# Context attention: the causal mask is added to the diagonal block by VectorE instead of by TensorE

## What was changed

VectorE adds the mask of unit k+1 in place in PSUM, ahead of the normalisation of unit k. The maximum waits for a semaphore of this addition instead of that of the scores. The product with the identity and the bf16 copy of the mask are gone. (The hunks that only drop `identb` from the arguments are left out.)

```diff
@@ -1424,7 +1424,6 @@
         tables = st.sb("tables", [P, 4, TT, DH])
         norm_rows = st.sb("norm_rows", [P, 4, DH])
         late = st.sb("late", [P, P])
-        lateb = st.sb("lateb", [P, P], BF16)
         prob = st.sb("prob", [P, 2, MEM + T])
         pT = [st.sb("pT0", [P, KT, T]), st.sb("pT1", [P, KT, T])]
         memT = pT[0][:, 0:HC, :]
@@ -1455,7 +1454,7 @@
         qk_moved = st.sem("qk_moved")
         rms_q = st.sem("rms_q")
         scale_ready = st.sem("scale_ready")
-        scores = st.sem("scores")
+        scores, masked = st.sem("scores"), st.sem("masked")
         tops = st.sem("tops")
         exps = st.sem("exps")
         normed = st.sem("normed")
@@ -1622,10 +1621,7 @@
                     pe.matmul(ps[:, 2 * (k % 2), :], q, kT[:, h // HG, 0:MEM], start=True, stop=True)
                     own = ps[:, 2 * (k % 2) + 1, :]
                     pe.matmul(own[:, 0:(i + 1) * P], q, kT[:, h // HG, MEM:MEM + (i + 1) * P],
-                              start=True, stop=False, skip_group_check=True)
-
-                    pe.matmul(own[:, i * P:(i + 1) * P], identb, lateb[:, :], start=False, stop=True,
-                              skip_group_check=True).then_inc(scores, 1)
+                              start=True, stop=True).then_inc(scores, 1)
 
                 def turn(k):
                     h, i = units[k]
@@ -1678,7 +1674,6 @@
         def _(dve):
             own = Chain(dve, v_own, 211)
             dve.wait_ge(tables_in, 49)
-            dve.tensor_copy(lateb[:, :], late[:, :])
             for a in range(4):
 
                 last = dve.tensor_tensor(tables[:, a, :, :], ln.xn[:, a % 2, :].rearrange("p (i d) -> p i d", i=TT),
@@ -1723,10 +1718,16 @@
                                   rk[:, j % 2, :].rearrange("p (a o) -> p a o", o=1).to_broadcast([P, 4, DH]),
                                   ALU.mult).then_inc(rope_done, 1)
 
+            def mask(b, k):
+                i = units[k][1]
+                own_block = ps[:, 2 * (k % 2) + 1, i * P:(i + 1) * P]
+                dve.wait_ge(scores, 1 + NU * b + k + 1)
+                dve.tensor_tensor(own_block, own_block, late[:, :], ALU.add).then_inc(masked, 1)
+
             def maximum(b, k):
                 h, i = units[k]
                 w = MEM + (i + 1) * P
-                dve.wait_ge(scores, 1 + NU * b + k + 1)
+                dve.wait_ge(masked, 1 + NU * b + k + 1)
                 own.inc(dve.tensor_reduce(top[:, k % 2:k % 2 + 1],
                                           ps[:, 2 * (k % 2):2 * (k % 2) + 2, :].rearrange("p a n -> p (a n)")[:, 0:w],
                                           AX.X, ALU.max))
@@ -1759,8 +1760,11 @@
                 own.wait()
                 own.inc(dve.tensor_scalar(q_scale[:, :, :], q_scale[:, :, :], SCALE, None, ALU.mult))
                 own.wait()
+                mask(b, 0)
                 maximum(b, 0)
                 for k in range(NU):
+                    if k + 1 < NU:
+                        mask(b, k + 1)
                     normalise(b, k)
                     if k + 1 < NU:
                         maximum(b, k + 1)
```

More of the change, by code:

```diff
@@ L1407, in attention_inputs, with context_attention @@
     }
-def context_attention(nc, ps, ident, identb, eps, eps6, x_in, x_out, dram):
+def context_attention(nc, ps, ident, eps, eps6, x_in, x_out, dram):
     SCALE = float(DH) ** -0.5
@@ L2529, in build @@
             elif s == "E":
-                context_attention(nc, ps, ident, identb, eps, eps6, at, to, dram)
+                context_attention(nc, ps, ident, eps, eps6, at, to, dram)
             elif s == "F":
```

## The computation

```python
def _L1_xattn_ref(x, h_ctx_kv, wq, wk, wv, wo, wk_ctx, wv_ctx, q_norm_w, k_norm_w):
    ...
    k_full = jnp.concatenate([k_ctx, k], axis=1)
    v_full = jnp.concatenate([v_ctx, v], axis=1)
    ...
    causal = jnp.where(j > i, -jnp.inf, 0.0).astype(x.dtype)
    mask = jnp.concatenate([jnp.zeros((L, T), x.dtype), causal], axis=1)
    scale = 1.0 / np.sqrt(HEAD_DIM)
    scores = jnp.einsum('blhd,bmhd->bhlm', q, k_full) * scale + mask
    probs = jax.nn.softmax(scores, axis=-1)
    out = jnp.einsum('bhlm,bmhd->blhd', probs, v_full)
    out = out.reshape(B, L, NUM_HEADS * HEAD_DIM)
    return out @ wo
```

## Baseline

| | |
|---|---|
| median of three runs | 5511.71 us |
| the profiled execution: its own time / its span | 5512.31 us / 5510.5 us |
| TensorE matmul busy | 4357.4 us (79%) |
| VectorE busy | 2880.8 us (52%) |
| ScalarE busy | 1864.4 us (34%) |
| GpSimd busy | 1538.6 us (28%) |
| mask product, line 1627 | 256 instructions, 0.22 us each |
| maximum, line 1730 | 261.4 us busy in 256 instructions |

### Profiler output for the unedited kernel

How to read it: one execution, slowest core, us unless ns; L and a number is a source line. 1 busy time by engine, 2 the same in 40 slices (tenths; PEclk the granted TensorE clock), 3 DMA queues, 4 the chain that set the end, 5 groups by cost and what they waited for, 6 DMA issues and landing times. The chain is left out here.

```text
span 5510.5 us, 52457 instructions
## 1 busy us (share of the span) xinstructions
PE 4357.4 (79%) x14017; PEld 2225.6 (40%) x14032; DVE 2880.8 (52%) x4215; ACT 1864.4 (34%) x3158; POOL 1538.6 (28%) x1188
## 2 busy tenths in 40 slices
PE   5647434567778676769999999999995589999996
PEld 2323212222223232234544554554553455555553
DVE  6773388568495775945535534544544362222222
ACT  2322256343342433324524533533541002222221
POOL 0000000068292874910000000000000076665663
PEclk8879767789899898989999999999996599999998
DMA  1003301210101001030010001000003028888876
GB/s 47 30 8 124 147 8 38 86 62 16 69 0 45 40 15 69 0 121 23 1 39 23 1 27 36 1 24 31 1 1 138 0 77 198 199 202 202 195 140 158
DMA packets 163481, 363.76 MB, mean 66 GB/s; under 512 B 12016, under 2 KB 47472, under 8 KB 156016
## 3 DMA queue, kind: packets, MB, share of 16 engines
q1 hardware_dynamic: 120304, 261.05, 13.9%
q0 software_dynamic: 43008, 100.69, 9.4%
HBM read 272.57 MB, written 89.13 MB: 66 GB/s over the span
## 5 line engine op out<-in xcount | busy, mean ns | idle before, releaser
L1279 PE MATMUL ps<-mb_ring,ident 128*128 128x512 f32 x1024 | 538.2, 674 | 323.1 <-POOL mb_ring L1168 283.5
L1923 POOL TENSOR_SCALAR rt_at_row<-rt_count,rt_slot_row 128x128 f32<-128x128 f32 x128 | 83.2, 667 | 2038.5 <-DVE rt_entry L2162 2036.8
L1159 POOL TENSOR_TENSOR mb_ring<-mb_u,mb_bcs 128x2048 f32<-128x2048 f32 x128 | 577.8, 4517 | 31.1 <-PE ps L1279 30.4
L2417 PE MATMUL ps<-sp_w_gu,sp_xgT 128*128 x1536 | 530.2, 488 | 2.4 <-ACT sp_xgT L2368 2.3
L1279 PEld LDWEIGHTS ps<-mb_ring,ident 128*128 128x128 f32 x1024 | 207.2, 212 | 652.1 <-POOL mb_ring L1168 306.5
L1219 ACT ACTIVATE ps<-mb_dt,mb_neg_a 128x511 f32<-128x511 f32 x512 | 329.5, 681 | 325.9 <-DVE ps L1316 233.8
L1647 PE MATMUL ps<-ca_pT,ca_v 128*128 128x512 f32 (+3 forms) x1024 | 410.9, 525 | 0.6 <-ACT ca_pT L1544 0.5
L1533 ACT ACTIVATE ca_prob<-ps,ca_ntop,ca_q_scale 128x640 f32<-128x640 f32 (+3 forms) x256 | 267.4, 1044 | 419.5 <-DVE ca_ntop L1734 337.9
L1316 DVE TENSOR_TENSOR_SCAN ps<-ps,mb_ring 128x1024 f32<-128x1024 f32 x160 | 367.4, 2296 | 56.3 <-ACT ps L1219 50.6
L2435 PE MATMUL ps<-sp_w_d,sp_hidT 96*128 x768 | 361.2, 593 | 0.0
L2346 POOL DMA_INDIRECT out_rows<-sp_y,sp_out_idx x192 | 308.1, 1605 | 176.1 <-POOL sp_out_idx L2340 164.6
(11 more groups left out here) (392 smaller groups left out, 7386.7 us busy)
## 6 DMA issues: line engine op xcount, KB each, us to landing
sp_w_gu<-in_guT SPq DMA_DIRECT2D x64, 768.0 KB, 6.8
mb_bcs<-bc_rows SPq DMA_DIRECT2D x32, 1024.0 KB, 11.3
sp_w_d<-in_downT SPq DMA_DIRECT2D x64, 384.0 KB, 8.8
mb_ring<-residual SPq DMA_DIRECT2D x8, 1024.0 KB, 5.7
sp_parts<-out_rows SPq DMA_DIRECT2D x8, 1024.0 KB, 7.4
tm_x_rows<-in_x SPq DMA_DIRECT2D x4, 1024.0 KB, 5.1
residual<-tm_x SPq DMA_DIRECT2D x4, 1024.0 KB, 4.4
ma_ln_xn<-residual SPq DMA_DIRECT2D x4, 1024.0 KB, 6.5
```

Source lines behind the costliest of these rows:

```text
L1159: pool.tensor_tensor(ring[:, s:s + 2, :, :].rearrange("p s n t -> p (s n) t"), u[:, d % 2, :].rearrange("p (a t) -> p a t", a=1).to_broadc ...
L1279: last = pe.matmul(ps[:, d % 2, :], ident, slot(k)[:, i, :], start=(j == 0 and i == 0), stop=(j == PU - 1 and i == 1))
L2417: last = pe.matmul(ps[:, 2 + s % 2, 0:2 * FI], xgT[:, s % 2, c, :], w_gu[:, w * HC + c, :], start=(c == 0), stop=(c == HC - 1))
```

## Expected

TensorE was taken to bound the attention. Per head, waits of 0.7 and 0.2 us less four savings of 0.055 us made 0.68 us; over 64 heads +44 us, so 5555 us, range 5536 to 5575.

## On the chip

Slower: a run takes 0.62% more time than it did.

The changed kernel takes 5545.51 us (median of 4 runs, 5541.73 to 5546.82) against 5510.94 us before: a ratio of 1.0062, with a 95% interval of 1.0044 to 1.0079. It is slower by 34.6 us. The profiled execution of it took 5541.73 us, its span is 5539.9 us, 29.4 us more than before.

What follows compares the result with a forecast made beforehand.

Steps and rivals of the forecast that it cites:

- The forecast of slower: Whole kernel: 5555 us predicted, range 5536 to 5575; chance of slower 0.88, within 0.2% 0.06, faster 0.06.
- TensorE bounds the heads: Attention over heads: TensorE's products follow without a gap while VectorE waits, so TensorE work saved is time saved.
- The product gives back 0.05 us each, 14 us in all: Removed mask product on TensorE: 0.05 us from its start to the next product's, about 14 us for 256.
- One wait of 0.7 us in each head, at the short last part of the value product: Fourth part, 256 and 128 columns: its 0.71 us cannot hide VectorE's chain; TensorE waits 0.7 us once per head.
- A second wait of 0.2 us at the unit of 1024 columns: Unit where normalisation, maximum and exponential follow one another and are now delayed: one more likely wait, about 0.2 us.
- All 64 heads alike: Attention, 4 batches of 16 heads: the sum of 0.68 us for a head applied to all 64, +44 us.
- That VectorE has room for the addition: VectorE, one 128x128 addition per unit: an estimated 0.29 us, held by VectorE's idle time.

## Review

### Why the prediction was right, and where its sum was off

The main cause: the addition was placed ahead of the normalisation of the unit before, so that TensorE's transposes of a unit wait for the scores of the next one. This costs TensorE more than the removed product gave back. It is shown from both sides. With that wait alone in the kernel before, and no addition, the time was 5545.0 us, the same as the changed kernel's 5545.5. With the addition behind the normalisation in one unit of four, it was 5508.8 us, within 0.2% of the kernel before, which took 5514.1 us in the same set of runs.

**The forecast of slower, near 5555 us in a range of 5536 to 5575.** Measured were 5545.5 us, so direction and range hold. The expected loss was 44 us, and 34.6 us came. The terms behind it were less good than the sum.

**TensorE bounds the heads.** Right: a head took 14.47 us before, and 14.03 us when the mask product was left out with nothing in its place. TensorE time that was taken away came off the head.

**The product gives back 0.05 us each, 14 us in all.** This step failed: the term was mis-sized by a factor of two. Without the product the kernel took 5485.3 us against 5514.1, 29 us less, and 0.44 us less in a head, so 0.11 us for each product. The prediction read the cost as the distance from the product's start to the next one's, 0.05 us. The other 0.05 us stand in the duration of the value product behind it and not in its start: the value products of 512 and 256 columns were 12.8 us busier in all, over 256 mask products. The rows give a likely reason. This f32 value product is followed by one whose weight load of 0.19 us otherwise starts 0.43 us behind the load before it, and here the load before it had only the short mask product to run under, so the two came together, 0.11 us apart. That this is the reason was not tested apart. The Trainium skill says in "TensorE: Matmul & The Clock Gate", section "Back-to-back issue gap", that in a stream of weight loads and matmuls the spacing is set by both. By that rule the trace agrees: the product cost 0.11 us with the loads counted, where the start of the next product showed 0.05.

**One wait of 0.7 us in each head, at the short last part of the value product.** Right in place, and nearly in size. From the start of the value product to the transposes it was 1.29 us after the change and 0.65 us in the kernel without a mask product, so the wait is 0.64 us. (Before the change it was 0.71 us, of which 0.05 belong to the mask product.) The five transposes behind the wait took 0.05 us more as well. The prediction set addition and reciprocal one after the other, 0.29 and 0.17 us. The addition took 0.30 us as estimated, but the reciprocal started 0.20 us behind it, while the maximum, which does need the addition's result, starts 0.33 us behind an addition that stands right ahead of it. The Trainium skill, "VectorE: DVE Perf Modes", section "The DRAIN you can't avoid", says that a following operation that is not held starts earlier; the trace agrees, 0.20 us against 0.30.

**A second wait of 0.2 us at the unit of 1024 columns.** Right in place, too long: the transposes of this unit started 1.55 us behind the value product (3095.46 to 3097.01), against 1.51 us without a mask, and took 0.05 us more. That is 0.09 us, and just this is what a head took more than without a mask, 14.12 against 14.03 us, when only the unit behind the short part had its addition moved behind the normalisation.

So the head adds up. The waits cost 0.78 us (0.64 and 0.05 at the short part, 0.09 at the unit of 1024 columns), from 14.03 us without a mask to 14.81 us. The missing product gives back 0.44 us. A full head grew by 0.34 us, half of the forecast 0.68: the saving was 0.22 us larger than forecast, and the waits were some 0.12 us shorter.

**All 64 heads alike.** This step failed too, and it hid the first errors. The stretch from the start of a batch's units to the first move of an output grew by 3.3, 4.0, 4.3 and 2.4 us, 14 of the attention's 30.5 us, where 0.34 us for each of its two to three heads would give under 1 us. The first head of a batch has no value product of an earlier head, so nothing stands between the scores of the next unit and the transposes. In the first batch TensorE's idle time before the transposes grew there by 0.44 us in the first unit, 1.19 in the second and 0.78 in the fifth; in the third and fourth it had already waited 1.22 and 1.58 us before the change, and hardly more was added. The saving and the second wait made the sum too high, by 0.34 us in each head, and the first heads made it too low. That the total came within 10 us is in part luck.

**That VectorE has room for the addition.** Only in part. With the addition behind the normalisation everywhere, the loss vanished (5516.7 us, ratio 1.0006), but the gain of 29 us did not come either. The circle of maximum, exponential and normalisation needed 12.98 us of a head before. It took 14.29 us with four additions in it, and that was the time of the head. With three of the four additions ahead of the normalisation and one behind it a head took 14.12 us: in those three units VectorE waited for scores in any case (1.02, 1.22 and 1.10 us), and the long value product hid the later normalisation but for the 0.09 us.

The rest of the 34.6 us, some 4 us beyond the attention's own 30.5, is not explained. The median of the kernel before was 5510.9 us in one set of runs and 5514.1 us in another, a difference of nearly that size.

### What to carry to other kernels

Before an operation is put into an in-order engine's queue, read what stands behind it: work that was ready now waits for whatever the new operation waits for, even if the engine itself is half idle. Check this for the shortest stretch that hides it and for the first turn of a loop, where the hiding work isn't there yet, and not for the average turn. And size a short matmul by leaving it out, or at least with the durations and weight loads of its neighbours beside it, rather than by the distance between two starts.

### What the runs showed of the hardware

A mask product of 128 columns in bf16, between products in f32, cost 0.11 us (a head of 14.47 against 14.03 us) and not the 0.05 us to the next start. The f32 weight loads of 0.19 us behind it came 0.11 us apart instead of 0.43, since the first found only a short product to run under; this reading of the cost was not tested apart. After a wait, five transposes held TensorE for 0.59 us to the next scores (3115.32 to 3115.91), against 0.54 us where they followed without one (3106.70 to 3107.24, no mask).

In the first units of the first three batches TensorE stood idle for 3.00 us before the change and 3.44 us after, ahead of its first transposes, and soon after it the granted clock fell from 2.4 to 1.2 GHz: in the first batch before the change, two score instructions of 512 columns took 1.71 us to the next start (2577.84 to 2579.55) instead of 0.86 (2581.63 to 2582.49). In the last batch the longest idle time of that stretch was 1.63 us before and 2.07 us after, and the clock stayed at 2.4 GHz.

In the last batch a head of the changed kernel took 14.66 us, 0.15 less than in the three batches before it, while all took 14.47 us before the change. That last batch is written out behind the loop and waits for constants where the loop's waits take a register. VectorE's result was followed by the transposes within 0.06 us there (4005.85 to 4005.91), and within 0.14 us in the loop (3115.18 to 3115.32). That the registers are the cause was not tried.
